# Cross-attention scores from 64 rows each, alternating between the upper and lower rows of TensorE's array

### What is the reference?

```python
v = (values @ Wv.T).reshape(N, -1, H, D)          # H = 16, D = 32
k = (keys @ Wk.T).reshape(N, -1, H, D)            # 154 keys
q = (query @ Wq.T).reshape(N, Sq, H, D)
scores = jnp.einsum('nqhd,nkhd->nhqk', q, k)
scores = jnp.where(mask == 0, jnp.float32(NEG), scores)
attn = jax.nn.softmax(scores / jnp.sqrt(jnp.float32(D)), axis=-1)
out = jnp.einsum('nhqk,nkhd->nqhd', attn, v).reshape(N, Sq, E)
return out @ Wo.T
```

### What does the change do?

The three matmuls of a step's half are issued on 64 rows (rows 0 to 63 for half 0, rows 64 to 127 for half 1) of the queries and the keys, in place of all 128. Their order is changed too: the loop over the three pairs of high and low parts is the outer one, so that the two halves take turns. The number of matmuls, their columns, the banks and the waits stay as they are.

```diff
-                    for h in range(2):
-                        cols = slice(h * 2 * CTX, (h + 1) * 2 * CTX)
-                        last = product(pe, scores[:, 2 * (n % 2) + h, 0:2 * CTX],
-                                       [part[:, c, t * P:(t + 1) * P] for part in xqT[g % 2]], [part[:, c, cols] for part in keys],
-                                       True, True)
+                    for k, (left, right) in enumerate(((1, 0), (0, 1), (0, 0))):
+                        for h in range(2):
+                            rows = slice(h * P // 2, (h + 1) * P // 2)
+                            cols = slice(h * 2 * CTX, (h + 1) * 2 * CTX)
+                            last = pe.matmul(scores[:, 2 * (n % 2) + h, 0:2 * CTX], xqT[g % 2][left][rows, c, t * P:(t + 1) * P],
+                                             keys[right][rows, c, cols], start=(k == 0), stop=(k == 2))
                     last.then_inc(xs_full, 1)
```

### What does the profiler show before the change?

One profiled execution on the slowest core, in us unless ns is written; L12 is line 12 of the kernel. 1 busy time (PEld: TensorE's weight loads), 2 busy tenths in 40 slices (PEclk: granted clock), 3 DMA queues, 4 the chain that ended last, 5 costly groups with the idle time before them and its releaser, 6 DMA issues.

```text
span 418.1 us, 6414 instructions; the slowest of 8 cores (402.2 to 418.1 us)
## 1 busy us (share of the span) xinstructions
PE 384.3 (92%) x2120; PEld 322.6 (77%) x2120; DVE 218.5 (52%) x743; ACT 173.4 (41%) x468; POOL 124.8 (30%) x210
## 2 busy tenths in 40 slices
PE   3678899959999999999999999899999999999894
PEld 2476489839888988888888997586999878778673
DVE  0142751325322333233663667998578889546863
ACT  1322602125212131212731768876396885722211
POOL 8302212200400050001300334765253465425531
PEclk9969777876888888888999999999999999999999
DMA  6999100058000140010600039000110000010001
GB/s 165 306 304 292 55 0 3 2 152 274 1 2 0 52 151 0 2 37 15 201 26 2 25 108 273 7 27 26 27 27 0 2 4 24 4 50 0 27 25 75
DMA packets 20095, 28.95 MB, mean 69 GB/s; under 512 B 2528, under 2 KB 9952, under 8 KB 20064
## 3 DMA queue, kind: packets, MB, share of 16 engines
q1 hardware_dynamic: 20064, 28.56, 22.2%
HBM read 23.69 MB, written 4.87 MB: 68 GB/s over the span
## 4 chain that ended last, share of the span: by engine, by line
PE 84%; DVE 5%; DMA 5%; issue 2%; ACT 2%; SPq 0%; POOLq 0%; POOL 0%; DVEq 0%; ACTq 0%
PE mmp L42 16%; PE mmp L44 16%; PE mmp L43 16%; PE scores L42 6%; PE scores L44 5%; PE scores L43 5%; PE trp L745 5%; DMA xT_whole<-xT_pairs_in 4%; PE trp L882 3%; PE scores L775 3%; PE mmp L905 2%; PE mmp L903 2%; PE mmp L767 2%; PE trp L892 1%; PE mmp L758 1%
## 5 line engine op out<-in xcount | busy, mean ns | idle before, releaser
L1026 ACT ACTIVATE xprobs<-xprobs,shift 128x154 f32<-128x154 f32 x128 | 52.4, 413 | 20.3 <-DVE shift L1237 20.3
L631 POOL TENSOR_TENSOR xr_lo<-xr_whole,xr_hi 128x1024 fp32r<-128x1024 f32 x8 | 18.9, 2376 | 74.4 <-ACT xr_hi L987 74.4
L1234 DVE CUSTOM_DVE_ANT_0 xprobs<-scores,mask_row 128x154 f32<-128x154 f32 x128 | 33.0, 313 | 5.0 <-ACT xpT L1034 2.9
L42 PE MATMUL scores<-xT_hi,qT_lo 128*128 128x512 f32 (+1 forms) x80 | 33.2, 414 | 1.5 <-issue 1.5
L1166 DVE CUSTOM_DVE_ANT_0 probs<-scores,alibi 128x512 f32<-128x512 f32 (+1 forms) x20 | 12.7, 637 | 38.9 <-PE scores L44 38.9
L44 PE MATMUL scores<-xT_hi,qT_hi 128*128 128x512 f32 (+1 forms) x80 | 32.5, 407 | 0.0
L43 PE MATMUL scores<-xT_lo,qT_hi 128*128 128x512 f32 (+1 forms) x80 | 32.5, 406 | 0.0
L42 PE MATMUL mmp<-xr_hi,pT_lo 128*128 128x512 f32 x72 | 30.7, 427 | 0.0
L44 PE MATMUL mmp<-xr_hi,pT_hi 128*128 128x512 f32 x72 | 29.9, 416 | 0.0
L43 PE MATMUL mmp<-xr_lo,pT_hi 128*128 128x512 f32 x72 | 29.9, 415 | 0.0
L42 PE MATMUL mmp<-xT_hi,wqk_lo 128*128 128x256 f32 x64 | 21.1, 330 | 7.3 <-DVE xT_lo L1144 6.0
(11 more groups left out here) (215 smaller groups left out, 1099.6 us busy)
## 6 DMA issues: line engine op xcount, KB each, us to landing
xT_whole<-xT_pairs_in SPq DMA_DIRECT2D x8, 512.0 KB, 15.1
xr_whole<-x_pairs_in SPq DMA_DIRECT2D x8, 512.0 KB, 11.2
res<-x_own_in SPq DMA_DIRECT2D x8, 256.0 KB, 2.8
x_rows<-res SPq DMA_DIRECT2D x8, 256.0 KB, 2.0
x<-x_rows SPq DMA_DIRECT2D x8, 256.0 KB, 5.1
result<-y SPq DMA_DIRECT2D x8, 256.0 KB, 2.0
fold_wv<-ffn_wv_in SPq DMA_DIRECT2D x4, 256.0 KB, 5.5
wqk_whole<-attn_wqk_in SPq DMA_DIRECT2D x2, 512.0 KB, 10.1
```

Source lines behind the costliest of these rows:

```text
L42: pe.matmul(out, ll, rh, start=start, stop=False, skip_group_check=skip)
L631: pool.tensor_tensor(low[:], raw[:], high[:].bitcast(F32), ALU.subtract).then_inc(xr_lo, 1)
L1026: act.activation(head, head, ACT.Exp, bias=shift[:, n % RING, r:r + 1], scale=float(DH) ** -0.5, accum_out=row_sum[:, n % RING, r:r + 1]). ...
L1234: dve.tensor_tensor_reduce(xprobs[n % RING][:, r, :], scores[:, 2 * (n % 2) + r // 2, col:col + CTX], mask_row[:], 1.0, CUT, ALU.add, ALU. ...
```

### How long did it take before?

| what | value |
|---|---|
| time, median of 3 runs | 405.58 us (405.2 to 405.89) |
| the profiled execution: span of the slowest core, 7 | 418.1 us |
| cores 0 to 3 in it: median span, granted TensorE clock | 402.7 us, 0.968 |
| cores 4 to 7 in it: median span, granted TensorE clock | 417.8 us, 0.906 |
| TensorE (PE) busy on core 7 | 384.3 us, 92% |
| VectorE (DVE), ScalarE (ACT) busy on core 7 | 218.5 us, 173.4 us |
| chain of work that ended last, share of PE | 84% |

### What was expected?

TensorE was taken to bound the scores stretch, though not alone: 9 us saved by overlap less 4.8 us for shape changes, about 4 us net, part taken back by VectorE and ScalarE, 2.5 to 3 us at the end: 402.8 us, range 397 to 409.

### Faster or slower?

The edit saved 0.56% of the run time.

The changed kernel takes 403.66 us (median of 11 runs, 402.74 to 404.91) where the kernel before takes 405.58 (median of 11, 405.2 to 406.94): a ratio of 0.9944, with an interval of 0.9925 to 0.9962, or 1.9 us less.

What follows compares the result with a forecast made beforehand.

Steps and rivals of the forecast that it cites:

- What bounds the stretch: Cross-attention scores: TensorE is the fullest engine, 24.08 to 25 of 25 us, so its time counts, though not all of it.
- Whether the halves overlap: Score matmuls on the two row halves: saving taken as 9 us, the middle, for 32 steps.
- full overlap: Score steps: both halves run at the same time, a pair costs what one matmul does now, saving 13.4 us.
- a saving held back by weight loads: Score steps: weights load as often as before; if loads don't overlap, the saving is only 6 us.
- the pace of loading: Weight loads of 128 columns: about 0.108 us apiece, from eight transposes in 1.03 us against four in 0.60.
- The price of a change of shape: Around the 24 groups of score steps: about 0.1 us for each of 48 changes of array shape, 4.8 us.
- The net and the end: TensorE about 4 us shorter net in the scores; 2.5 to 3 us gained at the end, 402.8 us.
- The two mis-sized terms: Score steps on TensorE: the overlap saving of 9 us and the 48 changes of shape costing 4.8 us.
- this third term: Scores stretch: VectorE and ScalarE, at 18 to 21 of 25 us, and round trips take back an unpriced part.
- The other side: Score matmuls: halves don't overlap at all, only 48 changes remain, about 410 us; slower by over 0.2% had chance 0.28.
- What the turns do: Score matmuls: neighbours go on different halves of the array; if these run together, a pair costs what one does now.

### Why the time fell by 1.9 us, and where the prediction was right and wrong

**The main cause.** A step makes the scores of one tile of queries and four heads with six matmuls, three for each half of the columns. These halves are now multiplied at the same time on the two halves of the array's rows: the six matmuls take 0.42 us instead of 0.84, which is 13.4 us for the 32 steps. But the steps stand in 24 separate groups among work that uses all 128 rows, and going to 64 rows and back costs about 0.34 us each time, 8.2 us. What is left, 5.2 us, becomes 1.9 us at the end. Two pairs of runs show the two terms. With both halves computed from the upper 64 rows, so that nothing can overlap but the shape still changes, a single step became 0.34 us longer than with all rows, and cores with a mean clock of 0.955 or more took 408.95 us in the median against 402.2 of the kernel before. With one small useless matmul on 64 rows ahead of each group the kernel took 430.48 us, against 423.27 with the same matmul on 128 rows (421.64 with neither): 0.30 us per group in the trace, 7.2 us in all, of which 6 to 7 show in the times.

**What bounds the stretch.** The prediction said that TensorE does, though not alone. Right: of 7.2 us of useless changes of shape 6.1 came out in the median span of a core, and with both halves computed from the upper rows 6.8 of 8.2. Of the 5.2 us of savings much less did: on cores 1 to 3 the stretches around the groups gave back 2.9 to 3.1 us, and after the last of them a core was 1.65 to 2.1 us further ahead than at the first. Here lengthening the engine that bounds cost most of what was added, and shortening it ran into the next limit. TensorE's waits for the row maxima of VectorE went from 2.6 to 3.9 us on core 0, and the weight loads' waits for ScalarE's exponentials from 0.5 to 3.3 us.

**Whether the halves overlap.** The prediction took 9 us, about the middle between full overlap (13.4 us) and a saving held back by weight loads (6 us), because eight transposes took 0.43 us more than four, 0.108 each, which it read as the pace of loading. This term was mis-sized: the trace shows two loads side by side in 0.19 us and a pair of matmuls every 0.14 us, so the loads for different halves overlap too and the saving on TensorE was the full 13.4 us. Transposes that follow each other on all rows, from which the 0.108 was read, didn't show that. The Trainium skill, "TensorEngine Tiling (Array Packing)", section Key Properties, says that different tiles can execute weight loads and matmuls in parallel; this trace agrees, with those 0.19 and 0.14 us.

**The price of a change of shape.** The prediction took 0.1 us for each of 48 changes, 4.8 us, from the gap behind the products on 32-column tiles. Measured are 0.34 us for going to 64 rows and back (an excursion), 8.2 us for the 24 groups. The term had the right kind and was too small: the gap it used (0.57 us less two rounds of about 0.24) is the one boundary behind those products, up to the start of the next matmul. It left out that the next group starts without its weights loaded ahead: around the scores the load path idles 0.17 us on the way in and 0.18 us on the way out. The load path of core 0 before the change had such gaps on both sides of the 32-column products:

```profile
236.21 0.16 PEld L903 LDWEIGHTS mmp<-xpT,ctx_vm 128*32 128x32 f32 x8 [0.17 <-issue]
236.78 0.30 PEld L905 LDWEIGHTS mmp<-ends,ctx_vr 128*128 128x128 f32 x2 [0.41 <-issue]
```

The Trainium skill, "TensorEngine Tiling (Array Packing)", section Key Properties, has a rule for it, that changing the tiling mode, and not just the tile, drains the engine; the trace agrees, by those idle times of 0.17 and 0.18 us.

**The net and the end.** Forecast were 4 us net on TensorE and 2.5 to 3 us at the end, 402.8 us. The two mis-sized terms nearly cancel, 5.2 us instead of 4.2. More was taken back by waits than forecast, 3.3 us of 5.2 where 1.2 to 1.7 of 4.2 were expected; this third term, for which the prediction had no price of its own, is why the gain was 1.9 us and not 2.5 to 3. The end came at 403.66 us, inside the range of 397 to 409 and on the side forecast. The number was close by luck in part: the saving was put 4.4 us too low and the price of the shapes 3.4 us too low.

**The other side.** The danger named was that the halves wouldn't overlap at all and only the changes of shape remain, about 410 us. It didn't happen, and it was priced too low, by the same small term: with the overlap taken away the kernel was 8.2 us slower by its time (413.22 us beside 404.91 and 405.2 of the kernel before) and 6.8 by the medians of core spans, not 4.4.

**What the turns do.** The prediction and the change both had the halves take turns. With 64 rows and the three matmuls of the upper half issued before the three of the lower, the ratio was 0.996 (0.9923 to 0.9997), the change's is 0.9944, and the trace shows the same pairs. With the turns but all 128 rows it was 1.0005 (0.9985 to 1.0025). The rows make the gain, not the turns.

**The clock.** On 6 of 8 cores the mean granted clock from 250 to 275 us was 0.93 after the change, as on core 0 before; on two it was 0.86. Core 0 is one of them, in the windows before (busy us of PE, PEld, VectorE, ScalarE and GpSimd, then the clock):

```profile
250.00:275.00 25.00, 22.55 (x145) 16.91 (x145) 22.00 (x82) 19.51 (x64) 16.89 (x33) 0.93 0.08 22
```

and after:

```profile
250.00:275.00 25.00, 22.53 (x143) 16.60 (x144) 21.20 (x79) 18.48 (x60) 16.43 (x33) 0.86 0.07 22
```

The fall to the lower level, 0.50 or 1.2 GHz, follows a stretch in which TensorE was nearly idle (0.28 us busy from 252 to 254 us before the change; 1.11 and 0.82 us busy in the two windows of 2 us from 250 to 254 after it), and after the change core 0 stayed at it longer. This core's groups saved 1.7 us where its neighbours' saved 2.9 to 3.1, and the whole difference lies in the two groups that start at 253.2 and 257.3 us, in its time at the lower level: they took 0.5 us more than before on core 0 and 0.8 to 0.95 less on the others. It explains why core 0 gained less, not the result of the kernel.

Still open is which wait takes how much of the 3.3 us that are missing between 5.2 and 1.9: they are spread over several groups, and no run took one of them away.

### What carries over to other kernels?

Block-diagonal products whose blocks lie on different halves of the rows can run two at a time on this array, here both with the halves in turns and with three matmuls of one half before three of the other. Count the excursions before the matmuls: here each one cost 0.34 us and each step gained 0.42, so a step that stood alone gained 0.08 and two in a row 0.50. By these numbers an order that puts more steps in a row should be worth more than the 64 rows alone; no run tried one. And a saving on the fullest engine can be worth less than a loss on it costs: here 1.9 us came out of 5.2 saved, and 6.1 of 7.2 added.

### What did the runs show of the hardware?

- Matmuls for the lower 64 rows overtook matmuls for the upper 64 rows that stood before them in the program: issued three and three, they ran in pairs 0.14 us apart. The Trainium skill, "TensorE: Matmul & The Clock Gate", Part 3, says that matmuls are strictly first in, first out, with no reordering; here the measurement decides, and across the two halves they started out of the program's order. Within a pair the matmul of the lower half started 10 to 12 ns after the other in the median, and the last matmul of a step, which reports the step as done, started after its partner in 30 or 31 of 32 steps on each core. In the changed kernel, with the halves in turns, the two lay about 5 ns apart and it was the earlier one in 7 to 12 of 32 steps; so that the last in the program is also the last to end is not shown.
- One 64-row matmul with 64 columns between 128-row matmuls cost 0.30 us more than one with 128 rows, nearly all of it ahead of the small matmul.
- 64 rows alone make a matmul no quicker: all on one half, they followed each other every 0.14 us for 308 columns, like those on 128 rows.
